# A second home for one tile's turned rows, the last tile in two halves, and another order of the engines at both ends

## What was changed

Four things are done. The turned rows of tile 14 get a place of their own in the first half of `V`, and the copies into `xT` of tiles 14 and 15 wait for an older product. The last tile is added in two halves, the first as soon as the first half of the columns is summed up, and each half is stored by a DMA of its own. The order of the calls is changed in the lists of all five engines in the first third and in the last units; in the units between, a few calls change places (`odd_values` goes ahead of `ffn_rounded`, for one). The SP list issues a store ahead of the loads for a later batch.

```diff
-        V = sb("V", [P, 2, 4, HALF])
+        V, V_r = whole_and_split("V", [P, 2, 4, HALF])
...
+        xT_last = V_r[:, 0, :, :].rearrange("p c n -> p (c n)").rearrange("p (s k n) -> p s k n", s=2, n=P)
...
+        def turned(j):
+            return (xT_last if j == 2 * BATCH - 2 else xT)[:, 0, :, :]
...
             def store(j):                                             # SP
                 b, r = j // 2, j % 2
+                if j == 2 * BATCH - 1:
+                    sp.wait_ge(half_added, 1)
+                    sp.dma_start(out[b, r][:, 0:HALF], x_tile(b, r)[:, 0:HALF]).then_inc(half_out, 16)
+                    sp.wait_ge(f_evac, j + 1)
+                    sp.dma_start(out[b, r][:, HALF:D], x_tile(b, r)[:, HALF:D]).then_inc(st_out[b][r], 16)
+                    return
...
             def ffn_rest(j):                                          # TensorE
...
+                    if q == 0 and j == 2 * BATCH - 1:
+                        last.then_inc(half_full, 1)
...
             prepare_weights(12)                                       # TensorE's list
...
             query_spectra(4, corr_done, 8)
+            prepare_weights(14)
             even_values(4, vo_evac, 4)
             odd_values(4, ve_evac, 5)
-            prepare_weights(14)
             prepare_weights(15)
             outputs(2, vo_evac, 5)
+            turn_weights(3, p2o_done, 6)
             scores(4, qp_done, 10)
+            even_weights(3, wf_done, 4)
             turn_rows(0, corr_done, 10)
-            turn_weights(3, p2o_done, 6)
-            even_weights(3, wf_done, 4)
             even_values(5, x1_step, 9)
...
             def round_rows(j):                                        # ScalarE
                 act.wait_ge(ft_full, j + 1)
-                if j > 0:
+                if j == 2 * BATCH - 1:
+                    act.wait_ge(f_full, j - 1)
+                elif 0 < j < 2 * BATCH - 2:
                     act.wait_ge(f_full, j)
...
             round_values(5)                                           # ScalarE's list
+            row_sums(3)
+            copy_weights(3)
+            copy_scores(4)
             normalize_rows(0)
             prepare_weights(12)
-            copy_scores(4)
+            round_rows(0)
             prepare_weights(13)
             prepare_weights(14)
-            row_sums(3)
-            round_rows(0)
-            copy_weights(3)
-            prepare_weights(15)
-            row_squares(3)
...
             def add_ffn(j):                                           # VectorE
...
+                    dve.wait_ge(half_full, 1)
+                    tt(rows[:, 0:HALF], rows[:, 0:HALF], fo_ps[:, 0, :], ALU.add).then_inc(half_added, 1)
+                    dve.wait_ge(f_full, j + 1)
+                    tt(rows[:, HALF:D], rows[:, HALF:D], fo_ps[:, 1, :], ALU.add).then_inc(f_evac, 1)
+                    return
```

More of the change, by code:

```diff
@@ L127, in build @@
         first_step = sem("first_step")
+        half_full, half_added, half_out = (sem(n) for n in ("half_full", "half_added", "half_out"))
         vl2_done, kv_fold, kv_hi, kv_lo = (sem(n) for n in ("vl2_done", "kv_fold", "kv_hi", "kv_lo"))
@@ L146, in x_tile, with turned_rest @@
             return xr[:, b % RING, r, :]
+        def turned(j):
+            return (xT_last if j == 2 * BATCH - 2 else xT)[:, 0, :, :]
+        def turned_rest(j):
+            return (xT_last if j == 2 * BATCH - 2 else xT)[:, 1, :, :]
         def x_half(u):
@@ L210, in _ @@
             load_values(3)
[L211 to L226, removed]
-                store(k)
+            for k in range(0, 8):
+                store(k)
+                if k % 2 == 0:
+                    load_queries((k + 8) // 2)
+                    load_values((k + 8) // 2)
+            store(8)
+            store(9)
+            store(10)
+            store(11)
+            store(12)
+            store(13)
+            store(14)
             store(15)
+            sp.wait_ge(half_out, 16)
             for b in range(BATCH):
@@ L360, in ffn_rest @@
                     for k in range(KD):
-                        last = mm(fo_ps[:, q, :], xT_lo[:, k, :], w_hi[:, k, q * HALF:(q + 1) * HALF],
+                        last = mm(fo_ps[:, q, :], turned_rest(j)[:, k, :], w_hi[:, k, q * HALF:(q + 1) * HALF],
                                   start=False, stop=(k == KD - 1))
+                    if q == 0 and j == 2 * BATCH - 1:
+                        last.then_inc(half_full, 1)
                 last.then_inc(f_full, 1)
+            even_values(0)
             query_spectra(0)
-            even_values(0)
+            odd_values(0, ve_evac, 1)
             prepare_weights(0)
+            scores(0, qp_done, 2)
             prepare_weights(1)
-            odd_values(0, ve_evac, 1)
-            scores(0, qp_done, 2)
             prepare_weights(2)
+            even_values(1, vo_evac, 1)
             query_spectra(1, corr_done, 2)
-            even_values(1, vo_evac, 1)
+            odd_values(1, ve_evac, 2)
+            scores(1, qp_done, 4)
             prepare_weights(3)
-            scores(1, qp_done, 4)
-            odd_values(1, ve_evac, 2)
             prepare_weights(4)
@@ L424, in _ @@
             ffn_rest(0)
-            for k in range(4, 11):
+            even_weights(4, wf_done, 5)
+            turn_rows(1, corr_done, 12)
+            even_values(6, x1_step, 12)
+            odd_weights(4, p2e_done, 10)
+            query_spectra(6, ft_lo, 2)
+            ffn_rounded(1)
+            odd_values(6, ve_evac, 7)
+            scores(6, qp_done, 14)
+            outputs(4, vo_evac, 7)
+            turn_weights(5, p2o_done, 10)
+            ffn_rest(1)
+            for k in range(5, 12):
                 even_weights(k, wf_done, k + 1)
@@ L436, in _ @@
                 ffn_rest(k - 3)
[L437 to L447, removed]
             even_weights(12, wf_done, 13)
@@ L455, in _ @@
             scores(14, qp_done, 30)
+            ffn_rest(9)
+            turn_rows(10, corr_done, 30)
             outputs(12, vo_evac, 15)
             turn_weights(13, p2o_done, 26)
-            turn_rows(10, corr_done, 30)
+            query_spectra(15, ft_lo, 11)
             even_weights(13, wf_done, 14)
-            ffn_rest(9)
+            even_values(15, x1_step, 39)
             odd_weights(13, p2e_done, 28)
             ffn_rounded(10)
-            even_values(15, x1_step, 39)
-            query_spectra(15, ft_lo, 11)
+            scores(15, qp_done, 32)
             outputs(13, ve_evac, 16)
             turn_weights(14, p2o_done, 28)
-            scores(15, qp_done, 32)
+            ffn_rest(10)
             even_weights(14, wf_done, 15)
-            ffn_rest(10)
             turn_rows(11, corr_done, 32)
@@ L473, in _ @@
             ffn_rounded(11)
+            turn_rows(12, ft_lo, 12)
             outputs(14, vo_evac, 16)
+            turn_weights(15, p2o_done, 30)
             ffn_rest(11)
-            turn_weights(15, p2o_done, 30)
-            turn_rows(12, ft_lo, 12)
             even_weights(15, wf_done, 16)
@@ L670, in _ @@
             round_values(1)
-            row_sums(1)
+            normalize_queries(1)
             copy_even_values(1)
             top_softmax(0)
-            row_squares(1)
+            prepare_weights(0)
+            prepare_weights(1)
+            double_last(1)
             all_exps(0)
             copy_scores(1)
+            row_sums(1)
+            row_squares(1)
+            prepare_weights(2)
+            copy_weights(0)
+            round_values(2)
             normalize_queries(2)
-            double_last(1)
@@ L679, in _ @@
             copy_odd_values(1)
-            prepare_weights(1)
-            copy_weights(0)
-            prepare_weights(2)
             prepare_weights(3)
             prepare_weights(4)
-            round_values(2)
             top_softmax(1)
+            all_exps(1)
             constant_term(0)
+            copy_even_values(2)
             normalize_queries(3)
-            all_exps(1)
-            copy_even_values(2)
+            copy_weights(1)
             prepare_weights(5)
             row_sums(2)
-            copy_weights(1)
+            copy_scores(2)
@@ L694, in _ @@
+            prepare_weights(6)
             row_squares(2)
-            prepare_weights(6)
+            constant_term(1)
             prepare_weights(7)
[L697 to L700, removed]
             prepare_weights(8)
             round_values(3)
+            prepare_weights(9)
+            copy_odd_values(2)
+            double_last(2)
             top_softmax(2)
             all_exps(2)
-            prepare_weights(9)
@@ L706, in _ @@
             copy_even_values(3)
-            double_last(2)
+            prepare_weights(10)
             copy_weights(2)
-            normalize_queries(5)
             output_sums(0)
+            normalize_queries(4)
             copy_scores(3)
             round_values(4)
+            copy_odd_values(3)
+            normalize_queries(5)
```

(235 more changed lines are left out.)

73 lines of the change are left out of this document (24 added, 49 removed).

## The computation

```python
x = x + tanh(g_xattn) * autocorrelation(layernorm(x), ctx, ctx)
x = x + tanh(g_ffn) * ffn(layernorm(x))          # x, ctx: (8, 256, 1024) float32

# autocorrelation, 8 heads of 128 columns: q, k, v of (batch, head, 256, 128)
corr = ifft(fft(q) * conj(fft(k)))               # along the 256 rows
w, idx = top_k(corr, 11); w = softmax(w)         # 11 best shifts of each column
out = sum_i w[i] * v[min(idx[i] + pos, 255)]

# ffn: E = R = 16
out = x @ W.T + b + einsum(h, probs, B)          # h = einsum('bsd,erd->bser', x, A)
```

## The kernel as it stood

| what | value |
|---|---|
| time, median of 3 runs | 510.67 us (509.52 to 511.95) |
| profiled execution, its own time | 512.31 us |
| profiled execution, its span | 510.5 us |
| mean granted TensorE clock | 0.983 |
| TensorE matmuls busy | 480.0 us (94%) |
| VectorE busy | 406.1 us (80%) |
| GpSimd busy | 324.7 us (64%) |
| ScalarE busy | 293.4 us (57%) |
| chain that ended last | PE 76%, POOL 7%, DVE 6%, ACT 5%, DMA 3%, issue 3% |

### One profiled run, no edit

The page is one execution under the profiler, slowest core; times in us unless marked ns, Lnnn a source line. Parts: engine busy times, 40 slices in busy tenths (PEclk is TensorE's granted clock), DMA queues, the critical chain, the costliest instruction groups (busy, mean ns, idle before and its releaser), DMA issues.

```text
span 510.5 us, 5956 instructions
## 1 busy us (share of the span) xinstructions
PE 480.0 (94%) x1914; PEld 322.2 (63%) x1914; DVE 406.1 (80%) x705; ACT 293.4 (57%) x592; POOL 324.7 (64%) x244
## 2 busy tenths in 40 slices
PE   8787999884999999999999999999999999999996
PEld 3345454543576767667667767676767667766774
DVE  1599999897689989897989898989898888658210
ACT  4458866577835756595759394939766615520200
POOL 0315879798569794968787879696969751410400
PEclk9898999998799999999999999999999999999999
DMA  7993203107000432024302070206101101011111
GB/s 252 408 379 124 82 0 125 43 40 247 1 0 20 146 121 86 0 83 156 134 1 84 21 268 1 82 2 247 42 31 53 53 31 42 0 42 42 42 41 42
DMA packets 11087, 46.13 MB, mean 90 GB/s; under 512 B 1712, under 2 KB 1712, under 8 KB 9136
## 3 DMA queue, kind: packets, MB, share of 16 engines
q1 hardware_dynamic: 10496, 45.75, 24.0%
q10 hardware_dynamic: 560, 0.00, 0.1%
HBM read 37.36 MB, written 8.39 MB: 90 GB/s over the span
## 4 chain that ended last, share of the span: by engine, by line
PE 76%; POOL 7%; DVE 6%; ACT 5%; DMA 3%; issue 3%; SPq 0%; ACTq 0%; DVEq 0%; POOLq 0%
PE fo_ps L354 22%; PE fo_ps L361 10%; PE vo_ps L333 5%; PE vo_ps L334 5%; PE tq_ps L266 5%; PE tq_ps L307 4%; PE xw_ps L316 3%; PE xw_ps L321 3%; PE xw_ps L326 2%; PE xw_ps L327 2%; PE xw_ps L322 2%; PE tq_ps L341 2%; PE fo_ps L255 2%; DMA pairs<-in_g_ffn 1%; POOL KV_r L1289 1%
## 5 line engine op out<-in xcount | busy, mean ns | idle before, releaser
L354 PE MATMUL fo_ps<-w_hi,xT_r 128*128 128x512 f32 x256 | 85.2, 414 | 2.2 <-ACT xT_r L646 2.2
L354 PE MATMUL fo_ps<-w_lo_r,xT_r 128*128 128x512 f32 x256 | 80.4, 395 | 0.0
L361 PE MATMUL fo_ps<-w_hi,xT_r 128*128 128x512 f32 x256 | 64.3, 403 | 0.0
L354 PEld LDWEIGHTS fo_ps<-w_hi,xT_r 128*128 128x128 f32 x256 | 47.9, 188 | 18.9 <-issue 5.3
L1312 POOL TENSOR_TENSOR WX<-WX 128x1024 f32<-128x1024 f32 x13 | 31.3, 2408 | 41.7 <-DVE WX L976 41.7
L354 PEld LDWEIGHTS fo_ps<-w_lo_r,xT_r 128*128 128x128 f32 x256 | 48.1, 188 | 11.7
L361 PEld LDWEIGHTS fo_ps<-w_hi,xT_r 128*128 128x128 f32 x256 | 47.3, 188 | 11.9 <-issue 1.4
L1306 POOL TENSOR_TENSOR prob<-left 128x512 f32<-128x512 f32 x32 | 40.1, 1273 | 16.7 <-DVE left L958 16.7
L1295 POOL TENSOR_TENSOR xr<-xr,gbias 128x1024 f32<-128x1024 f32 x16 | 38.1, 2382 | 18.5 <-ACT xhat L639 18.5
L1289 POOL TENSOR_TENSOR KV_r<-KV,KV_r 128x1024 fp32r<-128x1024 f32 x15 | 35.7, 2380 | 18.6 <-ACT KV_r L563 18.6
L1023 DVE TENSOR_TENSOR xr<-xr,fo_ps 128x1024 f32<-128x1024 f32 x16 | 19.4, 1215 | 33.3 <-PE fo_ps L361 33.3
(11 more groups left out here) (134 smaller groups left out, 1192.7 us busy)
## 6 DMA issues: line engine op xcount, KB each, us to landing
vt<-in_ctx SPq DMA_DIRECT2D x8, 1024.0 KB, 6.7
xr<-in_x SPq DMA_DIRECT2D x16, 512.0 KB, 3.5
out<-xr SPq DMA_DIRECT2D x16, 512.0 KB, 2.8
xq_sb<-in_xq SPq DMA_DIRECT2D x7, 1024.0 KB, 5.7
vl<-in_v_last SPq DMA_DIRECT2D x8, 512.0 KB, 4.5
w_lo<-in_W SPq DMA_DIRECT2D x8, 512.0 KB, 13.7
xq_sb<-in_xq SPq DMA_DIRECT2D x2, 512.0 KB, 6.2
xr<-in_B SPq DMA_DIRECT2D x1, 1024.0 KB, 13.0
```

Source lines behind the costliest of these rows:

```text
L354: mm(fo_ps[:, q, :], xT_hi[:, k, :], wt[:, k, q * HALF:(q + 1) * HALF], start=(k == 0 and wt is w_hi), stop=False)
L361: last = mm(fo_ps[:, q, :], xT_lo[:, k, :], w_hi[:, k, q * HALF:(q + 1) * HALF], start=False, stop=(k == KD - 1))
```

## A guess before measuring

The prediction took TensorE to bound the kernel from 160 us on, with gains only before that and in the last microseconds: 510.7 - 3 (idleness) - 2.5 (clock) - 1.2 (halves) = 504.0 us, range 498 to 510.5.

## Timing with the edit

Run time went up by 2.0%.

The changed kernel takes 521.37 us (median of 4 runs, 518.02 to 521.5), beside 510.1 us for the kernel before: a ratio over the runs of 1.020, 95% interval 1.016 to 1.024. It is slower by about 2%. The profiled execution took 518.02 us, with a span of 516.2 us and a mean granted clock of 0.989.

A forecast was written before the change was run, and what follows sets the result against it.

The forecast's parts named there:

- The middle can gain nothing: From 160 us on: TensorE is busy in 259.44 of 260 us, so no reordering in the middle can gain anything.
- The stretch around the load of the bias, 120 to 160 us, gives 5.5 us back: 120 to 160 us: about 3 of 7.8 us of TensorE idleness come back, plus 2.5 us from a less lowered clock.
- The rest of the start, where VectorE is nearly full, counts as zero: Start outside the stretch around the bias: VectorE is nearly full there, so the new order was counted as zero.
- The halves save 1.2 us: End: last tile added and stored in halves; final add 1.22 to about 0.65 us, last store half as large: 0.6 + 0.6.
- the second home: End, tile 14's own place: brings nothing, as transposes of tiles 14 and 15 still stand behind the previous tile's whole product.
- The way to the other side: Start: the shuffled order opens another idle stretch of about 6 us, lowering the clock, costing 5 us: 514 us; slower 0.11.

## Review

### Why the prediction was wrong

The forecast was 504.0 us, faster by 1.3%; measured are 521.37 us, slower by 2%. The main cause, the largest of three, is the new order at the start, which the forecast had counted as zero outside of the stretch around the bias. Put into the kernel before together with the two halves of the last tile, it raised the time from 507.75 us (the halves alone) to 512.81 us; and one swap in GpSimd's list of the changed kernel, `fold_weights(0)` back ahead of `fold_values(2)`, took 5.3 of the 11.3 us away (516.03 us). The new order in the middle and in the last units cost the rest, about 3 us each between runs of like clock.

**The middle can gain nothing.** That was so: TensorE had been busy in 259.44 of 260 us. But it was read as if the middle could not lose either. With the new order in units 6 to 12 (and SP's new order of loads and stores) added to the new start, the time rose from 512.81 to 517.14 us. GpSimd's new list has `fold_values` of a later unit ahead of `fold_weights`; it takes up the chosen weights 1.64 us late, TensorE waits 0.35 us for them in each of seven units, and the period of a unit goes from 26.6 to 27.16 us. VectorE's list changed there too, but with GpSimd's order alone put back the first two of these units ran without the wait, at 26.60 us, under VectorE's new order. That kernel as a whole got slower, 526.83 us, because ScalarE then waited for the values, 5.35 us in one unit. Where TensorE is full, as here, the order had nothing left to win, and a loss is paid once per unit.

**The stretch around the load of the bias, 120 to 160 us, gives 5.5 us back.** The mechanism, a shorter wait behind the bias and with it a higher clock, was right; the size was too large. The transposes of the first rows waited 6.6 us in the kernel before and wait 1.1 us in the changed one, and TensorE is at full clock from 120 to 160 us (0.87 before). `turn_weights(2)` starts 6.1 us late (101.70 against 95.60 us) and `turn_weights(4)` only 2.3 us late (156.69 against 154.43 us), so the stretch between them gave back 3.8 us. Part of that is the clock of the one profiled run: with the halves alone, whose start is the older one, the clock in the stretch was 0.91, and against that trace 2.3 us come back.

**The rest of the start, where VectorE is nearly full, counts as zero.** This is the step that failed. The start was not read call by call. GpSimd's new list has the folding of the values of unit 2 ahead of the folding of the first weights; the values landed at 45.86 us, and GpSimd idled for 11.9 us up to then and took up the weights, chosen by 46.5 us, only at 50.6 us. TensorE waited 6.1 us for them. From 30 to 60 us its clock averaged 0.83 instead of 0.94, it was busy for 20.44 instead of 24.82 us, and VectorE, which had been nearly full, for 19.13 instead of 28.36 us. The Trainium skill states in "PSUM — Partial Sum Buffer", section "Engine vs sequencer instructions", that the queues of ScalarE, VectorE and GpSimd are strict FIFO; this case's trace agrees, with the 4.1 us from 46.5 to 50.6 us in which the weights stood behind the values. The lateness of the values has its own cause in the trace: SP's list, too, stood still, behind a load of queries that was issued at 30.51 instead of 19.27 us because ScalarE normalizes the queries of unit 1 later. That second link was read from the queue and not tried by itself; with the one swap in GpSimd's list the values were as late, and TensorE's wait was 2.0 us.

**The halves save 1.2 us, the second home nothing.** The halves alone took the kernel before from 510.69 to 507.75 us (95% interval of the gain 1.1 to 3.3 us); from the last matmul to the end of the span they save 1.5 us (3.2 against 4.8 us). The final add shrank from 1.22 to 0.69 us, about as forecast (0.65), and the time behind it, that of the last store, by 0.9 us instead of 0.6. The second home was not tried alone. In the code, ScalarE's copy of tile 14 now waits for no product and that of tile 15 only for the product of tile 13, but the transposes ahead of both copies still stand behind the whole product of the tile before, and TensorE still waits 1.11 us for each copy of 1.03 us, as forecast. Only the product of tile 14 itself, read from the new place, took 11.18 instead of 11.47 us, for which no run shows a reason.

**The last units.** They were priced only by the halves. Their new order costs another 4.2 us of median (517.14 to 521.37 us), about 3 us between runs of like clock. TensorE's waits for VectorE there, 1.0 us before the scores of unit 15 and 0.8 us in two pieces before `odd_weights`, were not there before. `scores(15)` now stands ahead of `outputs(13)` on TensorE, which fits the first of them; which of the lists makes these waits was not tried.

**The way to the other side.** The forecast had named another idle stretch of about 6 us in the start that pulls the clock down, with 514 us, and given 0.11 to slower. That is what the start did: a wait of 6.1 us, a lowered clock, and 512.81 us with the new start and the halves. The 8.6 us of median on top (about 6 us between runs of like clock) came from the middle and the last units, which the forecast had excluded.

### What to carry to other kernels

Before an engine's list is reordered, go through each new pair of neighbours in the lists that work in order and ask what the first of them waits for, and what stands behind it; a DMA list counts as one of them. A reordering of a stage in which the limiting engine is already full has little to win, and what it loses is multiplied by the number of rounds. Lists of several engines that were changed together should be put back together when a part is tested, as one list put back alone can make a wait that neither version has.

### What the runs showed of the hardware

GpSimd and VectorE held each other up where two of their operations met. In GpSimd's timeline of the changed kernel the subtraction of line 1282 takes 2.25 us, while VectorE chooses weights (line 972, 1.73 us):

```profile
257.99 1.30 POOL L1279 TENSOR_TENSOR KV<-vt 128x512 f32<-128x512 f32 x1
259.24 2.25 POOL L1282 TENSOR_TENSOR KV<-KV,vl 128x512 f32<-128x512 f32 x1
```

```profile
258.64 1.73 DVE L972 SCALAR_TENSOR_TENSOR left<-left,prob 128x1024 f32<-128x1024 f32 x1
```

In the kernel before the same two don't meet, and take 1.31 and 1.21 us:

```profile
263.13 1.31 POOL L1283 TENSOR_TENSOR KV<-KV,vl 128x512 f32<-128x512 f32 x1
```

```profile
256.20 1.21 DVE L958 SCALAR_TENSOR_TENSOR left<-left,prob 128x1024 f32<-128x1024 f32 x1
```

VectorE's operation starts within GpSimd's first one and ends 0.5 us late; GpSimd's next one, issued meanwhile, ends 0.9 us late. The Trainium skill states in "SBUF — State Buffer", section "SBUF: two separate sides", that the two share a pair of ports under an exclusive lock: of an operation of VectorE with two inputs in SBUF and one of GpSimd that reads SBUF, the one that starts first has the pair for its whole length and the other waits. This trace agrees: the subtraction took 2.24 to 2.28 us in all seven units of the middle and 1.29 to 1.31 us in the same units before. In one of the seven VectorE's operation began only as GpSimd's first one ended (313.48 against 313.59 us); it took 1.23 us, and the subtraction 2.28 us. The 0.9 us are more than the 0.35 us that TensorE waits for GpSimd in each of these units, so without the meeting there might be no wait (an estimate from these numbers; no run parts the two).

The same list of work can run at either clock level in the same place. In the profile of the kernel with the new start and middle and the older last units, TensorE's stretch from 130 to 134 us has

```profile
130.00:134.00 4.00, 3.91 (x17) 3.69 (x18) 3.11 (x5) 0.86 (x2) 3.84 (x5) 0.57 0.73 264
```

and in that of the changed kernel, which has the same lists there,

```profile
130.00:134.00 4.00, 3.51 (x20) 2.20 (x19) 3.93 (x6) 2.37 (x4) 3.92 (x4) 1.00 0.42 178
```

In both, TensorE had been idle for about half of the 4 us before. At the lower level (1.2 GHz for most of the stretch) the scores of unit 4 took 3.56 us, at the higher one 2.06 us, and the distance of the two runs grew from 0.35 us (130.09 against 129.74 us) to 1.86 us at `turn_weights(4)` (158.55 against 156.69 us). A third trace with these lists, that of the kernel with only the new start, had the higher level here (1.00). Two stretches like this one would make 3 us of the spread of 3 to 4 us between the runs of one kernel; this is an estimate, as the other runs have no trace that shows it.
